# Windowed similarities on row halves, with the mask written by ScalarE

## What was changed

The similarities of the two heads of a pair become two matmuls, on the lower and the upper 64 rows of the array, each of 64 columns, into the two banks of `sim_ps`; `k_t` loses its zero blocks. The mask is no longer a product: ScalarE copies it to `sim_ps`, and a matmul of zeros, one column wide, goes ahead of the similarities, which accumulate onto it. The copy of the turned keys becomes one instruction instead of two. `q_t`, `probs_t` and `o_t` get two buffers. The even heads now lie in one bank and the odd ones in the other, and VectorE's subtraction puts them back in order. The order of the phases changes on every engine. Cut to the core:

```diff
-        self.k_t = st.sbuf("k_t", [P, 2, PAIRS, 2, WINDOW + P])
+        self.k_t = st.sbuf("k_t", [P, 2, PAIRS, WINDOW + P])
...
-        q_t = st.sbuf("q_t", [P, PAIRS, P])
+        q_t = st.sbuf("q_t", [P, 2, PAIRS, P])
-        probs_t = st.sbuf("probs_t", [P, PAIRS, P])
+        probs_t = st.sbuf("probs_t", [P, 2, PAIRS, P])
-        o_t = st.sbuf("o_t", [P, PAIRS, P])
+        o_t = st.sbuf("o_t", [P, 2, PAIRS, P])
+        zero_b = st.sbuf("zero_b", [P, 1], BF16)
...
-                def onto_mask(t):
-                    for e in range(2):
-                        pe.matmul(sim_ps[:, e * 512:(e + 1) * 512], consts.ident_b[:],
-                                  consts.mask_b[:, t.j, :].rearrange("p (o k) -> p o k", o=1).to_broadcast([P, PAIRS, SPAN]),
-                                  start=True, stop=False, skip_group_check=True)
-
                 def similarities(t, pairs):
                     for c in pairs:
                         for w in range(WINDOWS):
                             rows = slice(w * WINDOW, (w + 1) * WINDOW)
-                            mm = pe.matmul(sim_ps[rows, c * 2 * SPAN:(c + 1) * 2 * SPAN], q_t[:, c, rows],
-                                           k_t[:, t.s, c, :, w * WINDOW:w * WINDOW + SPAN],
-                                           start=False, stop=(c == PAIRS - 1), skip_group_check=True)
+                            for e, half in enumerate(halves):
+                                mm = pe.matmul(head(sim_ps, c, e)[rows], q_t[half, t.s, c, rows],
+                                               k_t[half, t.s, c, w * WINDOW:w * WINDOW + SPAN],
+                                               start=False, stop=(c == PAIRS - 1), skip_group_check=True)
...
+                def claim(dst):
+                    pe.matmul(dst[:, 0:1], consts.ident_b[:], zero_b[:], start=False, stop=False, skip_group_check=True)
...  TensorE's step: Q's projection goes from the end of a step (p3) to its head (p2),
...  the up-projection's first chunks from the head of the next step to the end of this one
                 def step(m6, m5, m4, m3, m2, m1, t, p1, p2, p3, p4):
-                    if pair(m6):
...
-                        up((0, 1), up_psum)
+                    if p2:
+                        if t:
+                            pe.wait_ge(sim_sub, t.N + 1)
...
+                        project(p2, 0, sim_ps, wq_loaded, q_psum)
...
                         pe.wait_ge(kt_ready, p1.N + 1)
+                        pe.wait_ge(mask_ready, p1.N + 1)
+                        claim(sim_ps)
                         similarities(p1, lower)
...
-                        project(p3, 0, sim_ps, wq_loaded, q_psum)
+                    if t:
+                        mix(t, upper)
+                    if pair(m5):
...
+                        up((0, 1), up_psum)
...  ScalarE's step
-                        for e in range(2):
-                            rows = slice(e * HEAD_DIM, (e + 1) * HEAD_DIM)
-                            mm = act.copy(k_t[rows, p1.s, :, e, WINDOW:], turn_ps[rows].rearrange("p (c k) -> p c k", c=PAIRS))
-                        mm.then_inc(kt_ready, 1)
+                        act.copy(k_t[:, p1.s, :, WINDOW:], turn_ps.rearrange("p (c k) -> p c k", c=PAIRS)).then_inc(kt_ready, 1)
...
+                        if p2:
+                            act.wait_ge(q_normed, p2.N + 1)
+                        row = 0 if p1.at % NT < 2 else 1
+                        act.copy(heads(sim_ps), consts.mask[:, row, :].rearrange("p (o k) -> p o k", o=1)
+                                 .to_broadcast([P, HEADS, SPAN])).then_inc(mask_ready, 1)
...  VectorE's step
-                        dve.tensor_tensor(heads(probs[:, p1.s, :]), heads(sim_ps), by_head(top[:, p1.s, :]), ALU.subtract).then_inc(sim_sub, 1)
+                        dve.tensor_tensor(by_parity(probs[:, p1.s, :]), halved(sim_ps), by_head(top[:, p1.s, :]).rearrange("p (e c) k -> p e c k", e=2),
+                                          ALU.subtract).then_inc(sim_sub, 1)
```

More of the change, by code:

```diff
@@ L1101, in _, with head @@
                 lower, upper = range(PAIRS // 2), range(PAIRS // 2, PAIRS)
+                halves = slice(0, P // 2), slice(P // 2, P)
+                def head(t, c, e):
+                    return t[:, e * 512 + c * HEAD_DIM:e * 512 + (c + 1) * HEAD_DIM]
                 def project(t, part, dst, loaded, done):
@@ L1148, in mix @@
                             rows = slice(w * WINDOW, (w + 1) * WINDOW)
-                            mm = pe.matmul(kv_ps[rows, c * P:(c + 1) * P], probs_t[:, c, rows],
+                            mm = pe.matmul(kv_ps[rows, c * P:(c + 1) * P], probs_t[:, t.s, c, rows],
                                            v_span[:, t.s, w, :, c * HEAD_DIM:(c + 1) * HEAD_DIM], start=True, stop=True)
@@ L1161, in project_out @@
                     for c in range(PAIRS):
-                        mm = pe.matmul(small_ps[:, 0:DIM], o_t[:, c, :], wo[:, c, :], start=(c == 0), stop=(c == PAIRS - 1))
+                        mm = pe.matmul(small_ps[:, 0:DIM], o_t[:, t.s, c, :], wo[:, c, :], start=(c == 0), stop=(c == PAIRS - 1))
                     mm.then_inc(wo_psum, 1)
@@ L1188, in step @@
                         values(p1, 0)
+                    if p2:
+                        if m1:
+                            pe.wait_ge(mixed_done, m1.N + 1)
+                        elif p1:
+                            pe.wait_ge(k_normed, p1.N + 1)
+                        project(p2, 1, kv_ps, wk_loaded, k_psum)
+                    if p1:
+                        pe.wait_ge(qt_ready, p1.N + 1)
+                        if pair(m6):
+                            pe.wait_ge(hid_done, 3 * m6.M + 3)
+                        pe.wait_ge(k_roped, p1.N + 2)
+                        turn_qk(p1, K, kt_psum)
                     if m2:
@@ L1220, in step @@
                     if p1:
[L1221 to L1234, removed]
+                        pe.wait_ge(v_ready, 2 * p1.N + 1)
+                        values(p1, 1)
                     if p3:
-                        pe.wait_ge(xs_copied, p3.N + 1)
                         if m2:
                             pe.wait_ge(wo_added, m2.N + 2)
+                        pe.wait_ge(xs_copied, p3.N + 1)
                         pe.transpose(small_ps[:, 0:P], xs[:, p3.s, :], consts.ident[:]).then_inc(xst_psum, 1)
@@ L1285, in step @@
                             pe.wait_ge(pt_ready, t.N + 1)
+                        elif p1:
+                            pe.wait_ge(kt_ready, p1.N + 1)
                         pe.wait_ge(q_roped, p2.N + 2)
                         turn_qk(p2, Q, qt_psum)
-                    if t:
-                        mix(t, upper)
+                    if pair(m4):
+                        pe.wait_ge(xn_done, 4 * m4.M + 4)
+                        if p1:
+                            pe.wait_ge(v_ready, 2 * p1.N + 2)
+                        elif pair(m6):
+                            pe.wait_ge(hid_done, 3 * m6.M + 1)
+                        for s in range(BATCH):
+                            mm = pe.transpose(v_ps[:, s * P:(s + 1) * P], xn[:, s, :], consts.ident[:])
+                        mm.then_inc(xnt_psum, 1)
                     if pair(m5):
@@ L1296, in step @@
                         up((2,), up_psum)
[L1297 to L1302, removed]
-                        project(p3, 0, sim_ps, wq_loaded, q_psum)
+                    if t:
+                        mix(t, upper)
+                    if pair(m5):
+                        if p2:
+                            pe.wait_ge(qt_ready, p2.N + 1)
+                        elif t:
+                            pe.wait_ge(pt_ready, t.N + 1)
+                        elif m1:
+                            pe.wait_ge(ot_ready, m1.N + 1)
+                        up((0, 1), up_psum)
                 looped(pe, step, -3)
@@ L1334, in step @@
                 def step(m6, m5, m4, m3, m2, m1, t, p1, p2, p3, p4):
-                    if p4:
-                        act.wait_ge(ffn_added, p4.M + 1)
-                        act.copy(xs[:, p4.s, :], xa[:, p4.s, p4.j + 1, :]).then_inc(xs_copied, 1)
+                    if pair(m5):
+                        if m5.at % NT == 1:
+                            act.wait_ge(scale_loaded, front.CONSTANTS + SCALES * m5.l + SCALES)
+                        act.wait_ge(xnt_psum, m5.M + 1)
+                        act.activation(xn_t[:], v_ps[:, 0:2 * P], ACT.Identity, scale=g_col[:, 0:1],
+                                       bias=b_col[:, 0:1]).then_inc(xnt_ready, 1)
+                    if p1:
+                        act.wait_ge(qt_psum, p1.N + 1)
+                        act.copy(q_t[:, p1.s], turn_ps.rearrange("p (c k) -> p c k", c=PAIRS)).then_inc(qt_ready, 1)
+                    if t:
+                        act.wait_ge(sim_sub, t.N + 1)
+                        act.activation(probs[:, t.s, :], probs[:, t.s, :], ACT.Exp).then_inc(exp_done, 1)
                     if pair(m6):
```

(63 more changed lines are left out.)

74 lines of the change are left out of this document (19 added, 55 removed).

## What the kernel has to compute

```python
def local_attention(q, k, v):          # b=2, h=16, n=1024, d=64, window w=32
    bq = q.reshape(b, h, nw, w, d)
    bk2, bv2 = look(bk), look(bv)      # the window before and the own one: 64 keys
    mask = (it < jb) | (it > jb + w) | (jb == -1)
    sim = jnp.einsum('bhwie,bhwje->bhwij', bq, bk2) * QK_SCALE
    sim = jnp.where(mask, -jnp.finfo(sim.dtype).max, sim)
    attn = jax.nn.softmax(sim, -1)
    return jnp.einsum('bhwij,bhwje->bhwie', attn, bv2)

def attn_layer(x, Wqkv, qs, ksc, Wo):
    q, k, v = jnp.split(x @ Wqkv, 3, -1)       # 16 heads of 64 each
    q, k = l2norm(q) * qs, l2norm(k) * ksc     # then the rotary turn, with scales
    out = local_attention(q, k, v)
    return out @ Wo

for i in range(6):
    x = attn_layer(shift_tokens(x), Wqkv[i], q_scale[i], k_scale[i], Wo[i]) + x
    x = ffn_layer(shift_tokens(x), ln_g[i], ln_b[i], W1[i], b1[i], W2[i], b2[i]) + x
```

## Where the time went without the edit

| | |
|---|---|
| time, median of 3 | 2082.96 us (2082.45 to 2084.91) |
| profiled execution: its time | 2087.21 us |
| its span | 2085.4 us |
| TensorE (PE) busy | 1863.5 us, 89% |
| TensorE weight loads (PEld) busy | 1362.1 us, 65% |
| VectorE (DVE) busy | 1667.8 us, 80% |
| ScalarE (ACT) busy | 1373.8 us, 66% |
| GpSimd (POOL) busy | 1209.2 us, 58% |
| mean granted clock of TensorE | 0.961 of full speed |

### Its profile

The page is one execution under the profiler, slowest core; times in us unless marked ns, Lnnn a source line. Parts: engine busy times, 40 slices in busy tenths (PEclk is TensorE's granted clock), DMA queues, the critical chain, the costliest instruction groups (busy, mean ns, idle before and its releaser), DMA issues. The chain is left out here.

```text
span 2085.4 us, 52503 instructions
## 1 busy us (share of the span) xinstructions
PE 1863.5 (89%) x20373; PEld 1362.1 (65%) x20373; DVE 1667.8 (80%) x2496; ACT 1373.8 (66%) x2231; POOL 1209.2 (58%) x996
## 2 busy tenths in 40 slices
PE   4176679999999999998999999999999999999994
PEld 2144446777776767776777776777766777677774
DVE  7986578888887888887888887888887888888874
ACT  3033457777776777776777776777776777777763
POOL 2214376666666666665566664666666666666641
PEclk7588999999999999999999999999999999999997
DMA  0002022222222222222223222223222222222220
GB/s 26 11 0 84 1 57 65 65 59 76 72 69 65 62 59 76 64 71 72 52 60 84 72 61 59 59 62 87 72 52 68 60 79 72 63 72 53 60 60 21
DMA packets 95123, 124.23 MB, mean 60 GB/s; under 512 B 27916, under 2 KB 42192, under 8 KB 94928
## 3 DMA queue, kind: packets, MB, share of 16 engines
q1 hardware_dynamic: 94928, 121.55, 23.0%
HBM read 20.03 MB, written 1.05 MB: 10 GB/s over the span
## 5 line engine op out<-in xcount | busy, mean ns | idle before, releaser
L1427 POOL TENSOR_TENSOR local_roped<-local_roped,local_turned 128x1024 f32<-128x1024 f32 x192 | 454.1, 2365 | 166.0 <-DVE local_roped L1484 150.9
L1420 POOL TENSOR_TENSOR local_turned<-local_normed,local_tables 128x512 f32<-128x512 f32 x384 | 500.4, 1324 | 0.1
L1418 POOL TENSOR_TENSOR local_hold_p<-all_zero 128x1 f32<-128x1 f32 x192 | 117.5, 612 | 470.0 <-DVE local_normed L1478 464.4
L1107 PE MATMUL psum<-front_wqkv,local_xs_t 128*128 128x512 f32 x768 | 370.3, 605 | 1.5 <-DVE local_probs L1526 0.8
L1472 DVE TENSOR_REDUCE local_sums<-local_squares 128x16 f32<-128x1024 f32 x192 | 233.3, 1215 | 167.3 <-ACT local_squares L1313 167.3
L1351 ACT COPY front_k_t<-psum 64x1024 f32<-64x1024 f32 x192 | 193.1, 1006 | 102.7 <-PE psum L1120 101.6
L1484 DVE TENSOR_TENSOR local_roped<-local_normed,local_tables 128x1024 f32<-128x1024 f32 x192 | 238.5, 1242 | 12.4 <-DVE local_normed L1478 4.2
L1116 PE MATMUL psum<-front_wqkv,local_xs_t 128*128 128x512 f32 x384 | 201.0, 605 | 52.3 <-DVE local_hid_t L1489 42.8
L1478 DVE TENSOR_TENSOR local_normed<-psum,local_rnorm 128x1024 f32<-128x1024 f32 x192 | 231.0, 1203 | 9.5 <-ACT local_rnorm L1320 9.5
L1388 ACT COPY local_q_t<-psum 128x1024 f32<-128x1024 f32 x96 | 97.2, 1013 | 208.9 <-PE psum L1120 208.9
L1313 ACT ACTIVATE local_squares<-psum 128x1024 f32<-128x1024 f32 x192 | 196.4, 1023 | 56.7 <-PE psum L1107 54.4
(11 more groups left out here) (207 smaller groups left out, 3224.4 us busy)
## 6 DMA issues: line engine op xcount, KB each, us to landing
front_v_span<-local_v_rows SPq DMA_DIRECT2D x576, 128.0 KB, 2.4
front_v_span<-local_v_rows SPq DMA_DIRECT2D x380, 64.0 KB, 2.0
front_wqkv<-in_L_ffn_Wqkv SPq DMA_DIRECT2D x18, 512.0 KB, 3.6
front_wo<-in_L_ffn_Wo SPq DMA_DIRECT2D x6, 512.0 KB, 4.8
front_w<-in_L_ffn_W SPq DMA_DIRECT2D x6, 341.0 KB
rwkv_xin<-in_L_attn_x SPq DMA_DIRECT2D x2, 512.0 KB, 4.1
all_rotary<-in_rotary SPq DMA_DIRECT2D x1, 1024.0 KB, 6.3
out<-final_y SPq DMA_DIRECT2D x2, 512.0 KB, 3.2
```

Of the source, the lines that this page charges most:

```text
L1107: mm = pe.matmul(dst[:, c:c + 512], xs_t[:, t.s, 0:P], wqkv[:, part * INNER + c:part * INNER + c + 512], start=True, stop=True)
L1420: pool.tensor_tensor(heads(turned[:])[:, :, half:half + HALF], heads(normed[:, which, t.s, :])[:, :, HALF - half:HEAD_DIM - half], tab[:, ...
L1427: pool.tensor_tensor(roped[:, which, t.s, :], roped[:, which, t.s, :], turned[:], ALU.add).then_inc(roped_done, 1)
```

## Forecast, written ahead of the run

TensorE was taken to bound the local-attention layers' steps (18.75 us each). Mask 0.45 plus shorter wait 0.3 made 0.75 us a step, times 96 steps 72 us faster, 2,011 us; predicted 2,010 us, range 1,930 to 2,100.

## Timing with the edit

Run time went down by 0.57%.

The kernel with the change takes 2069.8 us in the median of five runs (2068.3 to 2075.7), against 2083.0 us before (2079.8 to 2088.4). The ratio is 0.9943, with a 95% interval of 0.9926 to 0.9959. So it is 0.6% or some 13 us faster, where 73 us (2,010 us) were forecast: the time lies inside the range of 1,930 to 2,100 us, but the gain is less than a fifth of the forecast one. The profiled execution took 2068.3 us, with a span of 2065.8 us (before: 2085.4).

A forecast was written before the change was run, and what follows sets the result against it.

The forecast's parts named there:

- That TensorE bounds the step: Local-attention layers: TensorE is busy 36.45 us of each 37.50 us (two steps), so it bounds the kernel.
- the new order brings 0.3 us a step: TensorE's wait for the gated hidden rows, 42.8 us in all: a part may go, counted as 0.3 us a step.
- the rest of the order: Order of the phases, apart from the wait for the gated hidden rows: worth nothing clear.
- The size of the similarities on row halves: TensorE's similarities: 128 records at an estimated 13 ns each, 1.7 us a step again, so little time gone.
- The fear that matmuls with their loads can't start closer than 26 ns: TensorE's similarities: 128 records take 3.3 us, step 0.9 us longer, 2,169 us; slower was given 0.21.
- The mask: the term: TensorE's two mask matmuls, 0.59 us a step, go; about 0.45 us of that is streaming and counted as gain.
- That ScalarE's work is even: ScalarE: writing the mask (about 1.0 us) offsets copying the keys once instead of twice (1,006 ns each).

## Review

### Why the forecast had the direction right and the size wrong

**The main cause.** The change made the kernel 13 us faster and not 73, because its new order, on which the forecast counted 29 us, cost 14 us, and because only a quarter of what the mask's product took of TensorE's time reached the end. With the similarities on row halves alone, in the old order, the kernel took 2066.3 us, 17 us less than the 2083.0 before. With the row halves and the new order, but the mask still TensorE's product, it took 2080.7 us, so the order and its double buffers cost 14 us. The mask's move then brought 11 us, to 2069.8. These were measured in different series and are good to some 4 or 5 us each, an estimate from the intervals of the ratios.

Two costs of the new order were found. One is 20 us at the turns of the layer loop: with VectorE's sum of Q's squares moved across the loop's branch and nothing else, the changed kernel took 2049.6 us. The other is 14 us where VectorE's floor under the sums of squares has come to lie beside GpSimd's products: with that instruction replaced by a reduction it took 2056.3 us, while the same replacement in the kernel before changed nothing (ratio 0.9996, 0.9986 to 1.0006). With both edits it took 2040.7 us, 42 us less than before the change. So without these two costs (29 us together) the new order would have brought some 14 us, by difference and so an estimate.

**That TensorE bounds the step, so that all it is spared arrives: this failed.** It was read from 36.45 us busy of 37.50. (That stretch isn't quite two steps; two steps took 36.7 us, 18.35 each. The share of 97% stands.) TensorE's blocks of similarities and mask became 0.86 us a step shorter by their lengths, 83 us in all. Its busy time over the program fell by 51 us, from 1863.5 to 1812.2, and its idle time grew by 32, from 222 to 254 (span less busy time): this is the 20 us between the two profiled spans. Of the 42 us that the row halves spare TensorE, 17 arrived; of the 40 us of the mask's product, 11 did (with the mask back on TensorE the changed kernel took 2080.7 us). In their place TensorE waits: idle for 53 of 1520 us before, 66 with the halves alone, 76 with the change. A wait of 4.7 us for K's norm, which VectorE writes once ScalarE has given the factor, became 14.3 and then 23.6 us (in 500 to 2000 us). So the waits name a chain through VectorE and ScalarE that was only just behind TensorE. That this chain sets the step is argued from them and not shown: VectorE's busy time alone (30.8 of 37.5 us before) doesn't, since 11 us less of it in the kernel before, with the floor replaced, gave nothing.

**That the new order brings 0.3 us a step by a shorter wait for the hidden rows, and nothing else clear: this failed on the second half.** The wait did fall, from 42.8 to 13.2 us, which is 0.3 us a step as counted. But other waits of TensorE grew by more, and the rest of the order, put at nothing, held the two costs.

The first is where the loop's branch falls. After it branches back over the layer loop TensorE stands still for 2.2 to 2.5 us before the change and 3.9 to 4.4 us after it, and VectorE for 4.2 us (seen as such at one turn) and 4.0 to 6.5 us; the profile names nothing that they wait for. Before, VectorE summed Q's squares while TensorE stood still, and VectorE's stall ran beside TensorE's next work. The change made Q's projection the first work after TensorE's branch, and left its sum the last before VectorE's. So the second stall began only when the first, the projection, the squares and the sum were done, and the gap between two tiles grew from 20 to 23 us to 26 to 28, four times. With VectorE's sum moved across the branch it was 20.5 to 21.6 us. The Trainium skill, in "Runtime: NRT & Kernel Launch", section "Instruction fetch mechanics", says that a taken branch out of the window of code at hand forces a fetch before the engine goes on. By that rule the stall belongs at the branch back and not in the inner loops of two steps, and the trace agrees: the steps of the inner loops, which branch back too, take 16.6 and 19.0 us like the others, and the gap at the turn's tile in the last layer, without a branch back, is 18.0 us. That it is a fetch no row here names.

TensorE's clock made the turns worse. After TensorE had idled for 3.9 to 4.4 us its granted clock was 0.50 to 0.55 over the first four records of Q's projection, the lower level of 1.2 GHz for nearly all of it, and these took 3.5 to 3.8 us instead of 1.98, at all four turns. With the branch moved and 3.2 to 3.7 us of idling, it was so at one turn (0.53), in part at another (0.80), and at two the clock was 1.00. Before the change Q's projection came ahead of the stall and was spared this.

The second is what an instruction of VectorE lies beside. The timeline of the change (start, length):

```profile
1014.74 3.49 POOL L1429 TENSOR_TENSOR local_turned<-local_normed,local_tables 128x512 f32<-128x512 f32 x2
...
1017.24 1.03 DVE L1487 TENSOR_SCALAR local_sums<-local_sums 128x16 f32<-128x16 f32 x1
```

The same two of the kernel before:

```profile
1004.05 2.52 POOL L1420 TENSOR_TENSOR local_turned<-local_normed,local_tables 128x512 f32<-128x512 f32 x2
...
1006.19 0.41 DVE L1474 TENSOR_SCALAR local_sums<-local_sums 128x16 f32<-128x16 f32 x1
```

The floor ends when GpSimd's product ends, at 1018.27 beside 1018.23, and before at 1006.60 beside 1006.57. Undisturbed it takes 0.17 us. The old order let it come 0.4 us before that end, the new one 1.0 to 1.2 us; its mean went from 243 to 663 ns. With the row halves alone in the old order it was 380 ns already, so a part of this comes with the shorter blocks and not with the order. The Trainium skill, in "SBUF — State Buffer", section "Who interferes with whom", says that an instruction like the floor (a `tensor_scalar`) can run in a mode that takes the pair of ports which VectorE shares with GpSimd, that whoever issues first has the pair for its whole instruction while the other is blocked, and that a `tensor_reduce` never contends on Trainium2. The runs agree: the floor ends with GpSimd's product, and the reduction in its place took 170 ns.

**The size of the similarities on row halves: right in direction, too careful.** 13 ns a record were estimated and 10 measured, so a block fell from 1.08 to 0.86 us, where none was counted. The fear that matmuls with their loads can't start closer than 26 ns, which would have made 2,169 us, did not come true. Loads start every 9.4 ns on two row halves, and every 23 ns on all 128 rows before.

**The mask: the term was right for TensorE and wrong for the time.** 0.45 us a step were counted and 0.42 us left TensorE, but a quarter of it reached the end: with the mask put back on TensorE the changed kernel took 2080.7 us instead of 2069.8.

**That ScalarE's work is even: right.** 1373.8 us of busy time became 1352.0, and its wait for the turned Q fell from 208.9 to 96.7 us.

What is left open: the step after the second tile of the later layers takes 19.9 to 20.7 us where others of its kind take 19.0, 6 us in all, and the first six tiles take 3 us more than before. Neither was tried. Nor was it tried which part the double buffers have in the new order's 14 us.

### What to carry to other kernels

When a reordering rotates a loop on one engine, look where each engine's branch back falls along the chain between them. Work that crosses from one engine's head to another's tail put their stalls one behind the other here, and moving one phase across the branch, which changes nothing in the steady order, gave 20 us. Before counting on what the busiest engine is spared, ask how much the next one has left; here about a third of 83 us passed. And when an instruction's mean length changes with the order alone, look at what the neighbour engine runs when it ends.

### What the runs showed of the hardware that was not expected

- Float32 matmuls of 64 rows, 32 columns of weights and 64 moving columns start every 10 ns on two row halves and four column groups, each with a weight load of its own; with 128 rows, 128 moving columns and the same column groups it was every 26 ns.
- After the branch back over the layer loop TensorE stood still for up to 4.4 us and VectorE for up to 6.5 us. With VectorE's branch moved to where it waits anyway, its stall no longer showed and the kernel took 20 us less.
- After 3.9 to 4.4 us of idling at that branch TensorE's granted clock was 0.50 to 0.55 for its next four records, which took 3.5 to 3.8 us instead of 1.98.
- A floor over 128x16 elements, 0.17 us by itself, took 1.03 us beside a product of GpSimd, and a scaling of 128x64 elements, 0.31 us by itself, took 2.15 us; a reduction of the same size as the floor took 0.17 us in both orders.
